# Three-layer graph network: how the last edge of each node is found in layer 0

### What is the reference?

```python
def sage_conv(x, src, dst, Wl, bl, Wr):
    agg = segment_max(x[src], dst, num_segments=x.shape[0])
    agg = where(isfinite(agg), agg, 0.0)
    return agg @ Wl + bl + x @ Wr

h = maximum(layernorm(x), 0.0)
h = leaky_relu(sage_conv(h, src, dst, Wl1, bl1, Wr1), 0.01)   # 128 -> 256
h = leaky_relu(sage_conv(h, src, dst, Wl2, bl2, Wr2), 0.01)   # 256 -> 256
h = leaky_relu(sage_conv(h, src, dst, Wl3, bl3, Wr3), 0.01)   # 256 -> 128
return x + h
```

### What does the change do?

The histogram goes. `dst` is split into two bfloat16 parts, its low seven bits and the rest (both exact). For each tile of 128 nodes VectorE builds a 0/1 matrix `pick` that says which partition's run holds a node (first edge of the run at or below the node, first edge of the next run above it). TensorE multiplies `pick` with both parts, so that each node gets its run of 1564 `dst` values in PSUM, and ScalarE counts with two `Sign` passes how many lie up to the node and how many below it. This is done for two tiles in each of the first 25 ring steps of layer 0. The number of columns goes from 1563 to 1564 (it is rounded up to a multiple of 4). The source indices are loaded into another buffer first and copied. A scanned block is signalled after its successor's third column instead of its first. `CHAINS` is 1.

```diff
-LANE_BITS = 7
+CHAINS = 1
+RUNS = CHAINS * P
+SIGNAL_AT = CHAINS + 1
+TILE_MASK = 0x7FFFFF80
...
-                dve.wait_ge(sort_done, 6 * DMA)
-
+                dve.wait_ge(sort_done, DMA * (3 + LOADS))
+
+            dve.tensor_copy(src_turns, src_runs.rearrange("p (h j) -> p h j", h=CHAINS)).then_inc(prep_done, 1)
+            dve.wait_ge(prep_done, 1)
...
-                def make_hot(i, columns):
-
-                    dve.wait_ge(hot_used, i + 1)
-                    at = bass.ds(i * RING_COLS, columns)
-                    dve.tensor_tensor(hot[:, 0:columns, 0:P], ..., ALU.is_equal).then_inc(hot_ready, 1)
-                    dve.tensor_tensor(hot[:, 0:columns, P:HOT], ..., ALU.is_equal).then_inc(hot_ready, 1)
+                def pick_from(i, h):
+
+                    dve.tensor_scalar(pick[:, h, bass.ds(i * (2 * P), 2 * P)], lane[:, :],
+                                      pick_bounds[:, bass.ds(i, 1), 2 * h:2 * h + 1].rearrange("p a b -> p (a b)"),
+                                      None, ALU.is_ge).then_inc(pick_lower, 1)
+
+                def pick_below(i, h):
+
+                    dve.wait_ge(pick_lower, i * CHAINS + (h + 1))
+                    at = bass.ds(i * (2 * P), 2 * P)
+                    dve.scalar_tensor_tensor(
+                        out=pick[:, h, at], in0=lane[:, :],
+                        scalar=pick_bounds[:, bass.ds(i, 1), 2 * h + 1:2 * h + 2].rearrange("p a b -> p (a b)"),
+                        in1=pick[:, h, at], op0=ALU.is_lt, op1=ALU.mult).then_inc(pick_ready, 1)
...
-                def scan_step(i, last):
-                    dve.wait_ge(column_scanned, RING_COLS)
-                    dve.sem_inc(column_scanned, -RING_COLS)
-                    if l == 0:
-                        make_hot(i, LAST if last else RING_COLS)
+                def scan_step(i, last, picks):
...
-                            if c:
-                                dve.wait_ge(column_scanned, c)
+                            carried = RING_COLS if c <= SIGNAL_AT else 0
+                            dve.wait_ge(column_scanned, carried + c + 1 - CHAINS)
...
-                            if u == 0:
-                                dve.wait_ge(column_scanned, c + 1)
+                            if u == SIGNAL_AT:
+                                dve.wait_ge(column_scanned, carried + c - 1)
                                 if b == 0:
+                                    dve.sem_inc(column_scanned, -RING_COLS)
                                     stage_block(i, BLOCKS - 1, 0)
...
+                        if picks and b in (1, 2):
+                            for h in range(CHAINS):
+                                if b == 1:
+                                    pick_from(i, h)
+                                else:
+                                    pick_below(i, h)
...
-                def histogram(i, columns):
-
-                    pe.wait_ge(hot_ready, i * 2 + 2)
-                    for c in range(columns):
-                        mm = pe.matmul(hist_ps[:, 0:TILES], hot[:, c, 0:P], hot[:, c, P:HOT],
-                                       start=False, stop=False, skip_group_check=True)
-                    mm.then_inc(hot_used, 1)
+                def select_run(i, p):
+
+                    pe.wait_ge(below_counted, i * 2 + (p + 1))
+                    sel = sel_ps[p % SEL_BUFS]
+                    for c in range(CHUNKS):
+                        for h in range(CHAINS):
+                            chosen = pick[:, h, bass.ds(i * (2 * P) + p * P, P)]
+                            more = 2 if c == CHUNKS - 1 else 0
+                            pe.matmul(sel[:, c, 0:CHUNK + more], chosen,
+                                      dst_low[:, h, c * CHUNK:(c + 1) * CHUNK + more],
+                                      start=(h == 0), stop=False, skip_group_check=True)
+                            mm = pe.matmul(sel[:, c, 0:CHUNK], chosen, dst_high[:, h, c * CHUNK:(c + 1) * CHUNK],
+                                           start=False, stop=(h == CHAINS - 1), skip_group_check=True)
+                    mm.then_inc(selected, 1)
...
+                def count_run(j, p):
+
+                    act.wait_ge(selected, j * 2 + (p + 1))
+                    act.wait_ge(upto_counted, j * 2 + (p + 1))
+                    sel = sel_ps[p % SEL_BUFS]
+                    signs_of = [signs[k][:, :].rearrange("p (c j) -> p c j", c=CHUNKS) for k in range(2)]
+                    nc.scalar.activation(signs_of[0], sel[:, :, 0:CHUNK], ACT.Sign,
+                                         bias=node[:, 1, bass.ds(j * 2 + p, 1)], scale=-1.0,
+                                         accum_out=upto[:, bass.ds(j * 2 + p, 1)]).then_inc(upto_counted, 1)
...
+                    nc.scalar.activation(signs_of[1], sel[:, :, 0:CHUNK], ACT.Sign,
+                                         bias=node[:, 2, bass.ds(j * 2 + p, 1)], scale=-1.0,
+                                         accum_out=below[:, bass.ds(j * 2 + p, 1)]).then_inc(below_counted, 1)
...
-    cols = -(-edges // P)
+    runs = CHAINS * P
+    run = -(-edges // (4 * P)) * 4 // CHAINS
```

More of the change, by code:

```diff
@@ L18 @@
 RING_COLS = BLOCKS * BLOCK_COLS
+CHAINS = 1
+RUNS = CHAINS * P
+SIGNAL_AT = CHAINS + 1
+BANK = 512
 TAIL_TILES = 10
@@ L27 @@
 NO_NODE = 1 << 20
+TILE_MASK = 0x7FFFFF80
 def gnn_program(nc, x, src, dst, weights, out):
     NODES, F_IN = x.shape
-    COLS = src.shape[1]
+    RUN = src.shape[1]
+    COLS = CHAINS * RUN
+    CHUNKS = -(-RUN // (BANK - 2))
+    CHUNK = RUN // CHUNKS
+    SEL_BUFS = 4 // max(2, CHUNKS)
     TILES = NODES // P
@@ L39, in gnn_program @@
     assert TILES % TAIL_TILES == 0
-    assert PAIRS < STEPS
+    assert PAIRS < STEPS and CHUNK * CHUNKS == RUN and COLS % 2 == 0 and CHUNKS <= 4
     shapes = [wl.shape for wl, _, _ in weights]
@@ L45, in gnn_program @@
     SIGNED = STEPS * BLOCKS + 1
-    assert TILES % 2 == 0 and PAIRS % STORES == 0 and (BLOCKS - 1) * BLOCK_COLS < LAST
+    assert TILES % 2 == 0 and PAIRS % STORES == 0 and (BLOCKS - 1) * BLOCK_COLS + SIGNAL_AT < LAST
+    assert LAST % CHAINS == 0 and KC_MAX * RUNS <= BANK
     def width(b, last):
@@ L78, in gnn_program @@
         h0_all = ring[:, second:second + TILES * F_IN].rearrange("p (t f) -> p t f", f=F_IN)
[L79 to L82, removed]
+        PICK_WORDS = CHAINS * TILES * P // 2
+        assert second >= TILES * F_IN and second + max(TILES * F_IN, PICK_WORDS) <= RING_COLS * F_MAX
+        pick = ring[:, second:second + PICK_WORDS].bitcast(BF16).rearrange("p (h v) -> p h v", h=CHAINS)
         own = sb("own", [P, TILES * F_MAX])
@@ L105, in gnn_program @@
         ident = sb("ident", [P, P])
-        upper = sb("upper", [P, P])
         ones = sb("ones", [P, P])
[L108 to L112, removed]
+        prev_last = sb("prev_last", [P, CHAINS], I32)
+        next_first = sb("next_first", [P, CHAINS], I32)
+        disorder = sb("disorder", [P, 1])
+        run_start = sb("run_start", [P, CHAINS])
+        lead = sb("lead", [P, CHAINS])
+        joins = sb("joins", [P, CHAINS])
+        passes = sb("passes", [P, CHAINS])
+        lead_row = sb("lead_row", [P, CHAINS])
+        patch_row = sb("patch_row", [P, CHAINS], I32)
+        bounds = sb("bounds", [P, CHAINS, 2])
+        pick_bounds = sb("pick_bounds", [P, PAIRS, 2 * CHAINS])
+        node = sb("node", [P, 3, TILES])
+        diag = sb("diag", [P, 2, CHAINS, P])
+        join_row = sb("join_row", [P, 2, RUNS])
         stats = sb("stats", [P, TAIL_TILES, 6])
@@ L119, in gnn_program @@
         unsorted = sb("unsorted", [P, 1], I32)
-        count = sb("count", [P, TILES])
-        total = sb("total", [P, TILES])
+        upto = sb("upto", [P, TILES])
+        below = sb("below", [P, TILES])
+        run_id = sb("run_id", [P, TILES, 2])
+        signs = [sb(f"signs{k}", [P, RUN], BF16) for k in range(2)]
         zeros = sb("zeros", [P, 2 * F_MAX])
         empty_row = sb("empty_row", [1, F_MAX])
-        no_hot = sb("no_hot", [P, HOT], BF16)
-        upto = sb("upto", [P, TILES])
+        own_edges = sb("own_edges", [P, TILES])
         ends = sb("ends", [P, TILES])
-        zero_tiles = sb("zero_tiles", [P, TILES])
         h_in = [sb(f"h_in{b}", [P, F_MAX]) for b in range(2)]
@@ L133, in gnn_program @@
         h_out = [sb(f"h_out{k}", [P, 2 * F_MAX]) for k in range(STORES)]
[L134 to L145, removed]
+        carry_scan = sb("carry_scan", [P, KC_MAX, RUNS])
+        incoming = sb("incoming", [P, KC_MAX, RUNS])
+        patch = sb("patch", [P, CHAINS * F_MAX])
+        spare_ps = ps("spare_ps", [P, 4, BANK])
+        turn_ps = [ps("turn_ps0", [P, BANK]), ps("turn_ps1", [P, BANK]), spare_ps[:, 0, :]]
+        mm_ps = [ps("mm_ps0", [P, BANK]), ps("mm_ps1", [P, BANK]), spare_ps[:, 1, :]]
+        carry_ps, back_ps = spare_ps[:, 2, :], spare_ps[:, 3, :]
+        sel_ps = [spare_ps[:, k * (4 // SEL_BUFS):k * (4 // SEL_BUFS) + CHUNKS, :] for k in range(SEL_BUFS)]
```

(123 more changed lines are left out.)

171 lines of the change are left out of this document (84 added, 87 removed).

### What does the profiler show before the change?

One profiled execution on the slowest core, in us unless ns is written; L12 is line 12 of the kernel. 1 busy time (PEld: TensorE's weight loads), 2 busy tenths in 40 slices (PEclk: granted clock), 3 DMA queues, 4 the chain that ended last, 5 costly groups with the idle time before them and its releaser, 6 DMA issues. The chain is left out here.

```text
span 6244.6 us, 24746 instructions
## 1 busy us (share of the span) xinstructions
PE 673.3 (11%) x3385; PEld 421.0 (7%) x3385; DVE 2620.8 (42%) x5779; ACT 209.3 (3%) x500; POOL 4656.0 (75%) x4852
## 2 busy tenths in 40 slices
PE   1011011101001760000000000066000000000003
PEld 0000000000000430000000000044000000000002
DVE  5444444444444433333333333453333333333335
ACT  1000000000000210000000000021000000000001
POOL 5777777777777777777777777767777777777776
PEclk7555555555555655555555555575555555555556
DMA  4333333333333666666666666667666666666665
GB/s 130 107 108 107 107 107 108 107 104 108 106 106 105 191 229 206 205 209 204 207 207 202 208 205 205 209 199 235 209 203 207 207 203 208 204 206 208 202 209 168
DMA packets 340292, 1087.26 MB, mean 174 GB/s; under 512 B 89909, under 2 KB 142394, under 8 KB 295978
## 3 DMA queue, kind: packets, MB, share of 16 engines
q0 software_dynamic: 206720, 529.51, 29.4%
q1 hardware_dynamic: 110330, 537.79, 22.7%
q10 hardware_dynamic: 23216, 19.67, 1.0%
HBM read 554.47 MB, written 532.15 MB: 174 GB/s over the span
## 5 line engine op out<-in xcount | busy, mean ns | idle before, releaser
L299 POOL DMA_INDIRECT ring<-features,stage x4689 | 4507.8, 961 | 1491.1 <-issue 1454.2
L540 DVE SCALAR_TENSOR_TENSOR ring<-ring,stage 128x256 f32<-128x256 f32 (+1 forms) x4689 | 2068.2, 441 | 3452.0 <-DMA ring<-features,stage 3321.7
L740 PE MATMUL carry_ps<-ident,ring 128*128 128x128 f32 x5 | 1.8, 445 | 3605.1 <-DVEq L555 3605.1
L712 PE MATMUL turn_ps<-ring 128*128 128x50 bf16 x1563 | 70.4, 218 | 1687.9 <-DVE ring L518 1687.9
L740 PEld LDWEIGHTS carry_ps<-ident,ring 128*128 128x128 f32 x5 | 0.9, 232 | 3606.2 <-DVEq L555 3606.2
L697 PE MATMUL mm_ps<-wr,h_turned 128*128 128x256 f32 (+1 forms) x500 | 220.8, 586 | 66.4 <-ACT h_turned L823 66.4
L514 DVE TENSOR_TENSOR ring<-turn_ps,dst_lane 128x6912 bf16<-128x6912 f32 (+1 forms) x29 | 213.0, 7343 | 12.1 <-DVEq L531 12.1
L849 ACT ACTIVATE agg<-zeros 128x512 f32<-128x512 f32 x75 | 47.3, 631 | 4042.2 <-PE mm_ps L769 4042.1
L712 PEld LDWEIGHTS turn_ps<-ring 128*128 128x128 bf16 x1563 | 66.5, 120 | 1704.3 <-DVE ring L518 1704.3
L330 POOL DMA_INDIRECT ring<-running_max_log,end_row x150 | 141.8, 945 | 51.5 <-issue 44.8
L699 PE MATMUL mm_ps<-b,ones 1*128 1x256 f32 (+1 forms) x300 | 154.0, 613 | 0.0
(11 more groups left out here) (90 smaller groups left out, 337.3 us busy)
## 6 DMA issues: line engine op xcount, KB each, us to landing
running_max_log<-ring SPq DMA_DIRECT2D x346, 1152.0 KB, 4.7
running_max_log<-ring SPq DMA_DIRECT2D x173, 576.0 KB, 2.9
ring<-features,stage POOLq DMA_INDIRECT x4689, 2.7
features<-h_out SPq DMA_DIRECT2D x50, 256.0 KB, 2.3
h_in<-features ACTq DMA_DIRECT2D x100, 128.0 KB
ring<-x SPq DMA_DIRECT2D x5, 640.0 KB, 8.2
features<-ring SPq DMA_DIRECT2D x5, 640.0 KB, 4.0
h_in<-features ACTq DMA_DIRECT2D x50, 64.0 KB
```

Of the source, the lines that this page charges most:

```text
L299: pool.indirect_dma_start(ring[:, c * w:(c + 1) * w], None, tables[l], bass.IndirectOffsetOnAxis(ap=stage[:, b, 0, u:u + 1].bitcast(U32), ...
L540: dve.scalar_tensor_tensor(out=slot(c), in0=slot(c - 1 if c else RING_COLS - 1), scalar=restart_now[:, b, u:u + 1], in1=slot(c), op0=ALU.a ...
L712: mm = pe.matmul(hist_ps[:, 0:TILES], hot[:, c, 0:P], hot[:, c, P:HOT], start=False, stop=False, skip_group_check=True)
```

### What were the times without the change?

| what | value |
|---|---|
| median of 3 runs | 6246.55 us |
| profiled execution, its own time | 6246.38 us |
| its span in the trace | 6244.6 us |
| GpSimd (POOL) busy | 4656.0 us, 75% |
| VectorE (DVE) busy | 2620.8 us, 42% |
| TensorE (PE) busy | 673.3 us, 11% |
| ScalarE (ACT) busy | 209.3 us, 3% |
| DMA traffic | 1087.26 MB, mean 174 GB/s |
| mean granted TensorE clock | 0.52 |

### Faster or slower?

Change in run time: +0.21%.

| | before | after |
|---|---|---|
| median of 24 runs each | 6245.61 us | 6259.05 us |
| lowest to highest | 6243.55 to 6248.29 us | 6256.67 to 6260.29 us |
| profiled execution, its own time | 6246.38 us | 6263.02 us |
| its span | 6244.6 us | 6261.3 us |

The ratio is 1.0021, 95% interval 1.0015 to 1.0027: 13.4 us slower. The profiled execution of the changed kernel took 4 us more than its median, so what the traces show as +16.7 us is +13.4 us between the medians of the timed runs.

What follows compares the result with a forecast made beforehand. GpSimd issuing gathers was taken to bound every layer, so the relieved work gained 0. Small costs of 3.8, 1.3, 0.5 and 0.5 us added 6.1 to 6246.5 us, giving about 6252 us, range 6246 to 6262 us.

Steps and rivals of the forecast that it cites:

- GpSimd, issuing gathers, bounds every layer: All layers: gather issue sets the time, one gather starting every 1.249 us in layer 0, every 1.281 us in layer 1.
- Taking the one-hots and the histogram away gains nothing: Ring steps: some 7.3 us each off VectorE, 213.0 us in all, and the histogram off TensorE, all hidden; gain 0.
- what ScalarE and TensorE take on is hidden: Layer 0: their added work costs nothing, as they are busy only 30 and 187 of 1900 us.
- Moving the work on the end rows at the end of layer 0 gains nothing: End of layer 0: VectorE idled 2.19 us for the patch row afterwards, so moving or shortening this work gains nothing.
- The copy of the source indices fits ahead of the first gather: Start: about 1 us of copying before the staging at 34.99 us has room before the first gather at 38.03 us.
- The preparation beside the first gathers stretches one of them: Start of gathering: preparation ends later and may lengthen one gather, +0.5 us.
- The column more: Every layer: one extra column costs 3.8 us of gathers and 1.3 us of scans behind the last landing.
- Blocks signalled two columns later: Log stores: the later signal delays the log's last stores a little, +0.5 us.
- the clue: Layers 1 and 2: gathers stand 0.032 us further apart than in layer 0, about 98 us over 3126 gathers.
- The strongest way to slower: Layers 1 and 2: wider gather spacing, about 98 us, grows by a fifth, giving 6272 us; clearly slower had chance 0.12.
- The sum of 6252 us: Whole kernel: 6246.5 us before plus 6.1 us of small added costs, about 6252 us.
- The likeliest case: Whole kernel: time stays within 0.2% of the kernel before, chance 0.84.

### Why the kernel became slower, and what of the prediction held

The main cause: VectorE's scans delay GpSimd's gathers that start at a certain distance behind them, and the change moved the scans to such distances in layer 0, where the gathers took 15.9 us longer in all. The kernel before waited, behind the first column of each block of nine, until that scan had ended, and only then signalled the block. The change signals behind the third column with a wait that is met already, so the pause goes and the second scan starts 0.39 us after the first instead of 0.58 us. One block of layer 0 before (first scan, copy of the indices, the other eight), then one of the changed kernel (three scans, copy, six scans):

```profile
1301.64 0.35 DVE L540 SCALAR_TENSOR_TENSOR ring<-ring,stage 128x128 f32<-128x128 f32 x1 [7.70 <-DMA ring<-features,stage]
1302.14 0.37 DVE L525 COPY stage<-edges 128x18 int32 x1
1302.22 3.06 DVE L540 SCALAR_TENSOR_TENSOR ring<-ring,stage 128x128 f32<-128x128 f32 x8
...
1299.47 1.12 DVE L601 SCALAR_TENSOR_TENSOR ring<-ring,stage 128x128 f32<-128x128 f32 x3 [7.58 <-DMA ring<-features,stage]
1300.51 0.17 DVE L589 COPY stage<-edges 128x18 int32 x1
1300.63 2.29 DVE L601 SCALAR_TENSOR_TENSOR ring<-ring,stage 128x128 f32<-128x128 f32 x6
```

A scan and a gather recur in fixed steps here, so the same gather is then hit in most blocks: layer 0's gathers ran over their undisturbed 943 ns by 18.2 us in all, against 2.3 us before (this sum is the excess, counted without the first 70 and the last 15 columns of a layer).

The profiled span grew by 16.7 us: 15.9 us of excess in layer 0, 3.7 us for the added column and 3.8 us more from the layers' last gathers to their patch gathers, less 4.7 us of excess in layers 1 and 2 and some 2 us elsewhere, 1.2 us of it because the first gather starts earlier.

With only this signal moved in the kernel before it took 10.1 us more (ratio 1.0017, 1.0008 to 1.0026), of the 13.4 us of the whole change; with only the pause put back into the changed kernel it took 3.5 us less than the kernel before (0.9993, 0.9984 to 1.0002). That wait alone shortened the profiled span from 6261.3 to 6245.3 us. With the wait and an early release of the log store it took 11.3 us less than the kernel before (0.9982), as the distances in layers 1 and 2 were better too, 28.5 and 29.0 us of excess against 37.2 and 39.3. How much of this the early store gave was not tried apart. With the signal two columns later still, the store was issued 0.87 us later in the block and the slow gathers stayed where they were, so the log store is not what delays them.

How the two engines meet is inferred. In layers 1 and 2 of the eight traces, 3234 of 3234 gathers that started 0.10 to 0.28 us after the start of a scan were slow (over 0.985 us), and none of the 17,335 that started over 0.32 us after one or beside none. The delay ends 0.12 to 0.13 us before the scan does, with either scan length (0.485 and 0.352 us). The Trainium skill, SBUF — State Buffer, section "Who interferes with whom", says that an instruction of VectorE with two SBUF inputs contends with one of GpSimd that reads SBUF. The trace agrees in kind: the scan has two such inputs, the gather reads its indices there. Of VectorE's two-port modes the page also says that whoever issues first gets the shared pair for the whole instruction and the other waits. No run here shows that the scan is in such a mode, and a gather that started within 0.08 us after the scan's start lost nothing, though the scan ran on for over 0.4 us.

Point by point:

- GpSimd, issuing gathers, bounds every layer: held. Its idle time ahead of the gathers stayed at 1490.7 us, 1455.3 us of it with nothing waited for, and the span moved with the gathers' own duration.
- Taking the one-hots and the histogram away gains nothing, and what ScalarE and TensorE take on is hidden: held. VectorE lost 276 us of work in the 1900 us of layer 0 from 92 to 1992 us, ScalarE took on 154 us and TensorE 73 us, while no gather but the first waited for anything that the profile shows. VectorE's new `pick` instructions are not free by themselves: four gathers beside them ran 0.5 us longer in all, and 31 gathers 4.7 us longer where the signal was back at the first column.
- Moving the work on the end rows at the end of layer 0 gains nothing: held. VectorE then waits 3.44 instead of 2.19 us for the patch row.
- The copy of the source indices fits ahead of the first gather: held. The staging ends at 34.92 us, the first gather at 36.88 us was released by the store of the features.
- The preparation beside the first gathers stretches one of them, +0.5 us: the first 70 gathers ran 0.3 us longer in all.
- The column more costs 3.8 us of gathers and 1.3 us of scans: the first held (3 steps of 1.25 us); from each layer's last gather to its patch gather, however, the three layers together took 3.8 us more (8.75, 11.60 and 12.56 us against 8.32, 10.45 and 10.37 us), where the prediction had 1.3 and 0.5 us for a later last store. With the column alone added to the kernel before this part grew by 1.8 us, with the signal alone moved by 2.5 us. Alone, the column cost 1.5 us (-3.7 to 7.5 by its interval).
- Blocks signalled two columns later cost 0.5 us, for later last stores: this is the step that failed. It measured 10.1 us by itself. In the profiled span of that run, 8.1 us longer, 2.5 us lay at the ends of the layers, where the prediction had its 0.5 us, and 5.9 us was excess, 12.4 us more in layer 0 and 6.5 us less in layers 1 and 2. The prediction did not ask what the signal's own wait did to VectorE's rhythm. It even had the clue: the gathers of layer 1 stand 0.032 us further apart than those of layer 0, 98 us over two layers. The greater part of that is this meeting of scans and gathers, 76.5 us of excess in layers 1 and 2.
- The strongest way to slower, by which these 98 us grow by a fifth through the later signals or the other spacing of the log's rows, to 6272 us: it did not come. The excess of layers 1 and 2 shrank from 76.5 to 71.8 us, and with the column alone added it was 73.8 us. The later signals did act on what lies behind these 98 us, but in layer 0, where the prediction looked for no such cost.

The sum of 6252 us was 7 us short. The likeliest case, within 0.2%, missed narrowly, since 0.21% more is slower by the bound that was set. The time itself lay in the range of 6246 to 6262 us, but that is no merit of the mechanism: the largest cost of all stood in the sum with 0.5 us, and happened to be smaller than the room above 6252 us.

What stays open: with the signal, copy and store all back at the first column the changed kernel still took 12.4 us more than the kernel before (ratio 1.0021, 1.0012 to 1.003), though its pause was back and its layer 0 at 7.5 us of excess, 4.7 us of it beside the new `pick` instructions. Its trace shows 8.3 us more than that of before: 2.6 us of excess, 3.7 us of the added column, 2.9 us at the ends of the layers, less some 1 us by an earlier first gather. The other 4 us of its timed difference lie in which executions were profiled: its own took 1.4 us less than its median, and the kernel before was profiled in one that took 2.6 us more than its median on that chip. Beside it stands the changed kernel with the wait alone put back, on another chip and 3.5 us under the kernel before. Its span is 7.6 us shorter, 7.0 us of that less excess in layers 1 and 2; why the timed runs put the two 16 us apart, each beside its own chip's kernel before, is not shown.

### What carries over to other kernels?

When an engine that does nothing but issue is the bound, look at the duration of its single instructions, not only at its waits: 0.1 us on one gather in nine cost 16 us here, and no wait, chain or share of busy time showed it. Where two engines work in fixed steps, sort the instructions of one by how long after the start of the other's last one they began; distances at which nothing is delayed (here under 0.08 and over 0.32 us) tell where to shift the work. Time even an edit of a few waits on the chip, since removing a pause on an engine with 60% idle time can slow the engine that sets the end.

### What did the runs show of the hardware?

- In eight traces, a scan of VectorE (two inputs in SBUF, 128x256 float32, 0.485 us) lengthens an indirect gather's 0.943 us on GpSimd by up to 0.27 us, if the gather starts 0.10 to 0.32 us after it; the two numbers add up to 0.36 us. With 128x128 (0.352 us) the sum is about 0.22 us.
- It is not the scan alone: VectorE's new `pick` instructions did the same, the second (128x256, 0.480 us) with the same sum of 0.35 to 0.36 us, and the first, which has one tensor as input (0.348 us), with 0.22 us. In the run with the signal back at the first column they hit 23 and 8 gathers.
- Whole one-hots of 7.4 us with one input in PSUM, by contrast, ran beside GpSimd in the kernel before without lengthening a gather: of 231 gathers that started while one of the two kinds of one-hots ran (7.4 and 3.0 us) none was over 0.985 us.
